# Weight quantization in pieces between attention slots instead of ahead of them, with two value buffers, split exponentials and per-block weight loads

## The chip, the cores and the metric

The program runs on the 8 NeuronCores of one Trainium2 chip. Every core runs the same instructions on its own data, and no core waits for another. The metric is the device time of one execution in microseconds (us), that of the slowest core; lower is better. All engines of a core (TensorE, VectorE, ScalarE, GpSimd, and SyncE, which here only issues DMAs) take their instructions strictly in the order in which they are written, and they meet only at semaphores.

## The reference

One transformer layer with x of shape (2, 8192, 1024): attention without projections (keys and queries are the same mean-centred, normalized x, 16 heads of 64), then a feed-forward network whose inputs and weights are rounded to small custom floats.

```python
x = x + attn(layernorm(x))
x = x + ffn(layernorm(x), w1, b1, w2, b2)
# attn, by head:
xc   = xh - mean(xh, over tokens)
corr = softmax(einsum('bthd,bThd->bhtT', xc, xc))
out  = einsum('bhtT,bThd->bthd', corr, xh)
# ffn, H = 4096; q(., e, m) rounds to e exponent and m mantissa bits:
h = relu(q(q(x,4,3) @ q(w1,4,3).T + q(b1,4,3), 5, 10))
y = q(q(h,4,3) @ q(w2,4,3).T + q(b2,4,3), 5, 10)
y = where(keep, y / 0.8, 0)          # fixed dropout mask
```

## The kernel before

Each core owns 2048 query tokens of one of the two batch entries and reads all 8192 keys of it. The code is one Python method, `P.emit`, run once for every engine: `self.op`, `self.opq` and `self.dma` put an instruction into the stream of the engine they name, `self.wait` puts a semaphore wait there. So the order of the calls is the order of the work on every engine, and nothing reorders it. `vop` is a VectorE instruction followed by a VectorE wait for its own completion.

The stages, in order:

1. Normalization: 64 token tiles of 128 are normalized on VectorE and stored as bf16 to the DRAM tensor Xn; eight transposing DMAs bring them back feature-major, VectorE subtracts the means, and they go to the DRAM tensor Kfm. The two biases are quantized.
2. Weight preparation, `w_prep` (called for w1, then for w2): a tile of 128 rows is loaded, quantized by `q43_tile` in slices of 1024 columns and stored to w1qn or w2qn. `q43_tile` is a chain that goes back and forth: two ScalarE activations (square, logarithm), 10 VectorE instructions, two ScalarE exponentials, 17 VectorE instructions. Its first ScalarE activation waits for all of VectorE's earlier work. After all tiles of a weight, transposing DMAs (L414) read it back column-wise into a staging buffer and GpSimd stores the buffer to w1qT or w2qT, one after the other (8 for w1, 32 for w2).
3. The main loop: four super-steps s = 0 to 3 of 512 queries, and a fifth pass s = 4. A super-step has eight slots p, one for each pair of heads. A slot loads the pair's keys (kch), then walks 64 key tiles kt. For each: two matmuls give the scores of the two heads (L560, L565, the two halves of a two-bank PSUM tile megaAB), one ScalarE exponential takes both (L572, etAB), and two matmuls with the values vsl accumulate ndA and ndB (L588, L593). TensorE's order is: scores of kt, then values of kt-1. megaAB and etAB have two buffers and vsl has four; one DMA loads the values of both heads of a tile. After the 64 tiles ScalarE copies the sums out (L607 to L613), VectorE takes two reciprocals (L618, L619), TensorE broadcasts them, VectorE scales and adds the residual.
4. In the slots of s = 1 to 3, behind the attention part, stand five units of the feed-forward network of super-step s-1 (`emit_ffn_unit`): 32 "hj" units (weight tile w1t, eight matmuls, then the chain `qh_tile` on VectorE and ScalarE) and eight "dj" units (weight tile w2t, 32 matmuls, `qy_tile`, mask, residual, store). s = 4 holds the last 40 units. w1t and w2t have two buffers, and each is filled by one DMA.
5. At the end of every super-step there is a second normalization, with a `q43_tile` of 512 columns for each of eight chunks, the xq phase.

Of the kernel before, what the change touches and what calls it, by code (L numbers as in the profile page):

```python
# [7 lines left out]
F32 = mybir.dt.float32  # L8
# [70 lines left out]
class P:  # L79

    def __init__(self, nc, cfg, t, eng_name, eng):
# [13 lines left out]
        self.vsl_free = [0, 0, 0, 0]  # L95
# [26 lines left out]
        self.hq_ready = 0  # L122

# [167 lines left out]
    def emit(self):  # L291
# [5 lines left out]
        id_ld = self.dma("sync", t["ident"], t["identin"], sem="l_id")  # L297
# [3 lines left out]
        for par in range(4):  # L301
# [4 lines left out]
        self.op("gpsimd", "gp", lambda e: e.memset(t["onesbf"], 1.0))  # L306
# [5 lines left out]
        self.wait("tensor", "l_id", id_ld)  # L312
# [69 lines left out]
        def w_prep(wsrc, nat, dst, nrow_tiles, ncols, stage, stage_sem):  # L382
            if cfg.NCH * SW >= 4096:
                WQ = 1024
                wbufs = (t["attnN"][:, 0:WQ], t["attnN"][:, WQ:2 * WQ],
                         t["attnN"][:, 2 * WQ:3 * WQ], t["attnN"][:, 3 * WQ:4 * WQ])
            else:
                WQ = SW
                wbufs = None
            for j in range(nrow_tiles):  # L390
                par = j % 2
                wb = t["wbuf"][par][:, 0:ncols]
                self.wait("sync", "dve", self.wbuf_done[par])
                ldv = self.dma("sync", wb, wsrc[j * 128:(j + 1) * 128, :],
                               sem=f"l_wb{par}")
                self.wait("vector", f"l_wb{par}", ldv)
                self.wait("scalar", f"l_wb{par}", ldv)
                self.wait("vector", "s_tr0", self.tr_store[0])
                for sl in range(ncols // WQ):
                    self.q43_tile(wb[:, sl * WQ:(sl + 1) * WQ],  # L400
                                  t["wq"][:, sl * WQ:(sl + 1) * WQ], WQ, 3,
                                  bufs=wbufs)
                self.wbuf_done[par] = self.cnt["dve"]
                self.wait("gpsimd", "dve", self.wbuf_done[par])
                self.wait("gpsimd", "s_tr0", self.tr_store[0])
                self.tr_store[0] = self.dma(
                    "gpsimd", nat[j * 128:(j + 1) * 128, :],
                    t["wq"][:, 0:ncols], sem="s_tr0")
            nat_done = self.cnt["s_tr0"]
            for ch in range(ncols // 128):  # L410
# [504 lines left out]
```

How the kernel before makes its waits and increments, by code:

```python
    def wait(self, engname, sem, val):  # L131
        if self.on(engname) and val > 0:
            self.eng.wait_ge(self.sems[sem], val)
# [1 line left out]
    def dma(self, q, out, in_, sem="ld"):  # L135
        v = self.bump(sem, 16)
        if self.on(q):
            self.eng.dma_start(out=out, in_=in_).then_inc(self.sems[sem], 16)
        return v
# [1 line left out]
    def op(self, engname, sem, fn):  # L141
        v = self.bump(sem, 1)
        if self.on(engname):
            fn(self.eng).then_inc(self.sems[sem], 1)
        return v
# [145 lines left out]
    def emit(self):  # L291
# [58 lines left out]
                t["xnc"][par], sem=f"s_vt{par}")  # L350
        p0_vt = [self.cnt["s_vt0"], self.cnt["s_vt1"]]
        for ch in range(cfg.NCH):
            par = ch % 2
            self.wait("sync", "s_vt0", p0_vt[0])
            self.wait("sync", "s_vt1", p0_vt[1])
            self.wait("sync", f"s_kc{par}", self.kb_done[par])
            if self.on("sync"):
                self.eng.dma_start_transpose(
                    t["kch"][par], t["Xn"][:, ch * 128:(ch + 1) * 128]
                ).then_inc(self.sems[f"l_kc{par}"], 16)
            ldv = self.bump(f"l_kc{par}", 16)
            self.wait("vector", f"l_kc{par}", ldv)
            self.vop(lambda e, par=par: e.reduce_sum(
# [18 lines left out]
        def w_prep(wsrc, nat, dst, nrow_tiles, ncols, stage, stage_sem):  # L382
# [32 lines left out]
                        stage[:, 0:nrow_tiles * 128],  # L415
                        nat[:, ch * 128:(ch + 1) * 128]
                    ).then_inc(self.sems[stage_sem], 16)
                sld = self.bump(stage_sem, 16)
```

## Time and profile before

| | |
|---|---|
| median of 3 runs | 10872.88 us (10862.23 to 10875.64) |
| the profiled execution | 10856.4 us, its span on the slowest core 10854.9 us |
| spans of the 8 cores | 10813.1 to 10854.9 us, granted clock 0.788 to 0.790 |
| TensorE matmul busy | 2751.5 us (25%) |
| VectorE busy | 5743.6 us (53%) |
| ScalarE busy | 3083.4 us (28%) |
| chain that ended last | VectorE 51%, ScalarE 18%, TensorE 12%, issue 11%, DMA 7% |

The span is the time from the first to the last instruction of a core; the run's own time is 1.5 us more. Busy time is the sum of an engine's instruction times. "Issue" in the chain is time in which the engine waited for nothing that the profile shows. The granted clock is the share of TensorE's full 2.4 GHz that it was given. None of the engines is busy more than 53% of the span: what bounds the kernel is the order in which they wait for each other, so the stages have to be read one by one.

### The profile page before, as it was taken

How to read it: one execution, taken by the hardware profiler on the slowest of the kernel's cores; microseconds unless marked ns; L12 is line 12 of the kernel's file. 1: busy time of each engine (PE TensorE's matmuls, PEld its weight loads, DVE VectorE, ACT ScalarE, POOL GpSimd, SP SyncE). 2: the span in 40 equal slices, each digit the busy share in tenths (PEclk: the TensorE clock that was granted, in tenths of full speed). 3: DMA queues.
4: the chain of work that ended last, by engine and by line, in shares of the span. 5: the costliest groups of instructions: out<-in, count | busy, mean ns of one | idle time of the engine just before them, and what ended most of it. 6: DMA issues, size and time to landing. Idle time of an engine off the chain costs nothing.

```text
span 10854.9 us, 59871 instructions; the slowest of 8 cores (10813.1 to 10854.9 us)
## 1 busy us (share of the span) xinstructions
PE 2751.5 (25%) x10512; PEld 750.3 (7%) x10512; DVE 5743.6 (53%) x8314; ACT 3083.4 (28%) x3217; POOL 100.4 (1%) x209
## 2 busy tenths in 40 slices
PE   0000000000016632433342243344224324421112
PEld 0000000000001100110110011011001001100001
DVE  7667774777700035445435544543554554357775
ACT  0011110111127743433441343344135334410001
POOL 0000000000000000000000000000000000000000
PEclk9999999999999976776776677677667767755556
DMA  4520002000022210110121011012101101200001
GB/s 117 143 68 23 20 23 85 23 23 23 10 79 49 49 32 22 27 38 22 25 50 33 22 27 38 22 25 49 33 22 28 37 22 26 49 23 10 11 18 38
DMA packets 1004821, 402.50 MB, mean 37 GB/s; under 512 B 961456, under 2 KB 965552, under 8 KB 996272
## 3 DMA queue, kind: packets, MB, share of 16 engines
q1 hardware_dynamic: 988208, 323.18, 13.1%
q0 software_dynamic: 16256, 75.51, 1.8%
q8 instruction: 109, 1.79, 0.1%
q14 instruction: 248, 2.03, 0.1%
HBM read 289.46 MB, written 75.50 MB: 34 GB/s over the span
## 4 chain that ended last, share of the span: by engine, by line
DVE 51%; ACT 18%; PE 12%; issue 11%; DMA 7%; DVEq 2%; ACTq 0%; SPq 0%; POOLq 0%; POOL 0%
ACT etAB L572 11%; DVE attnN L160 7%; DVE qb L160 5%; DVE qa L160 4%; DVE attnN L159 4%; PE ndA L588 4%; DVE qd L159 3%; PE megaAB L560 3%; PE ndB L593 2%; DVE qe L159 2%; DVEq L133 2%; DMA out_fm<-ych 2%; DMA w1qn<-hq 1%; DVE Drec L618 1%; DVE Drec L619 1%
## 5 line engine op out<-in xcount | busy, mean ns | idle before, releaser
L572 ACT ACTIVATE etAB<-megaAB,cpool 128x1024 bf16<-128x1024 f32 x2048 | 2214.3, 1111 | 638.4 <-PE megaAB L565 606.0
L560 PE MATMUL megaAB<-qfq,kch 64*128 64x512 bf16 x2048 | 814.5, 401 | 3239.0 <-DMA kch<-Kfm 3239.0
L618 DVE RECIPROCAL Drec<-Dall 1x512 f32<-1x512 f32 x32 | 106.9, 3341 | 2568.0 <-ACT Dall L613 2568.0
L588 PE MATMUL ndA<-etAB,vsl 128*65 128x512 bf16 x2048 | 797.0, 389 | 2234.4 <-DVE qc L237 1036.8
L565 PE MATMUL megaAB<-qfq,kch 64*128 64x512 bf16 x2048 | 814.7, 401 | 0.0
L593 PE MATMUL ndB<-etAB,vsl 128*65 128x512 bf16 x2048 | 798.2, 390 | 0.0
L450 PE MATMUL ffnps<-xq,w1t 128*128 128x512 bf16 x896 | 351.3, 559 | 1621.4 <-DVE qa L213 1393.4
L160 DVE SCALAR_TENSOR_TENSOR attnN<-attnN 128x1024 f32<-128x1024 f32 x576 | 705.7, 1225 | 60.6 <-DVE attnN L159 0.9
L218 ACT ACTIVATE qb<-qa 128x512 f32<-128x512 f32 x128 | 80.5, 629 | 1923.8 <-DVE qa L213 1923.8
L160 DVE SCALAR_TENSOR_TENSOR qb<-qd,qb 128x512 f32<-128x512 f32 (+1 forms) x806 | 554.9, 688 | 86.5 <-DVE qd L159 3.2
L560 PEld LDWEIGHTS megaAB<-qfq,kch 64*128 64x128 bf16 x2048 | 188.5, 93 | 4125.2 <-issue 4125.2
L159 DVE TENSOR_SCALAR attnN<-attnN 128x1024 f32<-128x1024 f32 x576 | 399.9, 694 | 62.6 <-DVE attnN L185 0.9
L588 PEld LDWEIGHTS ndA<-etAB,vsl 128*65 128x65 bf16 x2048 | 223.6, 109 | 2818.0 <-issue 2818.0
L484 PE MATMUL ffnps<-hq,w2t 128*128 128x512 bf16 x992 | 274.9, 446 | 521.2 <-DMA w2t<-w2qT 290.6
L230 ACT ACTIVATE qb<-qc,cpool 128x512 f32<-128x512 f32 x128 | 104.0, 813 | 1003.6 <-DVE qc L227 1003.6
L159 DVE TENSOR_SCALAR qd<-qb 128x512 f32<-128x512 f32 (+1 forms) x806 | 342.8, 425 | 87.3 <-DVE qb L160 1.4
L160 DVE SCALAR_TENSOR_TENSOR qa<-qe,qa 128x512 f32<-128x512 f32 x512 | 354.5, 692 | 55.5 <-DVE qe L159 2.8
L190 ACT ACTIVATE attnN<-attnN,cpool 128x1024 f32<-128x1024 f32 x64 | 79.4, 1240 | 786.1 <-DVE attnN L187 786.1
L159 DVE TENSOR_SCALAR qe<-qa 128x512 f32<-128x512 f32 x512 | 218.7, 427 | 55.0 <-DVE qa L160 0.9
L182 DVE TENSOR_SCALAR attnN<-attnN 128x1024 f32<-128x1024 f32 x64 | 44.4, 694 | 384.1 <-ACT attnN L177 160.4
L450 PEld LDWEIGHTS ffnps<-xq,w1t 128*128 128x128 bf16 x896 | 107.4, 128 | 1876.0 <-issue 1856.5
L593 PEld LDWEIGHTS ndB<-etAB,vsl 128*65 128x65 bf16 x2048 | 226.5, 111 | 0.0
(143 smaller groups left out, 4384.3 us busy)
## 6 DMA issues: line engine op xcount, KB each, us to landing
kch<-Kfm SPq DMA_DIRECT2D x32, 2048.0 KB, 8.3
vsl<-Xn SPq DMA_DIRECT2D x2048, 32.0 KB, 1.9
xbuf<-x_tok SPq DMA_DIRECT2D x64, 512.0 KB, 4.3
w1t<-w1qT SPq DMA_DIRECT2D x128, 256.0 KB, 3.0
w2t<-w2qT SPq DMA_DIRECT2D x32, 1024.0 KB, 8.0
Xn<-xnc POOLq DMA_DIRECT2D x64, 256.0 KB, 4.5
Kfm<-kch POOLq DMA_DIRECT2D x8, 2048.0 KB, 9.4
attnR<-w SPq DMA_DIRECT2D x16, 512.0 KB, 4.0
```

Source lines behind the costliest of these rows:

```text
L133: self.eng.wait_ge(self.sems[sem], val)
L159: self.vop(lambda e, c=c: e.tensor_scalar(b_ap, z_ap, c, None, ALU.is_ge))
L160: self.vop(lambda e, c=c: e.scalar_tensor_tensor(z_ap, b_ap, -c, z_ap, ALU.mult, ALU.add))
L450: self.opq("tensor", lambda e, ch=ch, mpar=mpar: e.matmul(t["ffnps"][mpar], t["w1t"][mpar][:, ch * 128:(ch + 1) * 128], t["xq"][:, ch * SW ...
L484: self.opq("tensor", lambda e, k=k, mpar=mpar: e.matmul(t["ffnps"][mpar], t["w2t"][mpar][:, k * 128:(k + 1) * 128], t["hq"][:, k * SW:(k + ...
L560: e.matmul(t["megaAB"][kpar][:, 0:SW], t["kch"][par][0:64, kt * 128:(kt + 1) * 128], t["qf"][0:64, p * SW:(p + 1) * SW], start=True, stop= ...
L565: e.matmul(t["megaAB"][kpar][:, SW:2 * SW], t["kch"][par][64:128, kt * 128:(kt + 1) * 128], t["qf"][64:128, p * SW:(p + 1) * SW], start=Tr ...
L572: self.op("scalar", "act", lambda e, kpar=kpar: e.activation(t["etAB"][kpar], t["megaAB"][kpar], AF.Exp, bias=cp[:, 3:4], scale=1.0))
L588: pvpar=pvpar: e.matmul(t["ndA"], t["vsl"][pvpar][:, 0:65], t["etAB"][pkpar][:, 0:SW], start=(pkt == 0), stop=(pkt == cfg.NKT - 1)))
L593: pvpar=pvpar: e.matmul(t["ndB"], t["vsl"][pvpar][:, 65:130], t["etAB"][pkpar][:, SW:2 * SW], start=(pkt == 0), stop=(pkt == cfg.NKT - 1)))
L618: self.vop(lambda e, h0=h0: e.reciprocal(t["Drec"][h0], t["Dall"][h0]))
L619: self.vop(lambda e, h1=h1: e.reciprocal(t["Drec"][h1], t["Dall"][h1]))
```

## The change

Stage 2 is gone as a stage. The same quantization is cut into 128 units, 64 that quantize (`wj`: 128 rows by 1024 columns, now in two slices of 512 with the common buffers qa to qd) and 64 that transpose (`wtr`: 1024 rows by 128 columns, with two staging buffers), in eight groups of 8 `wj` and then 8 `wtr`. They stand in a list from which `pump_prep` takes 10 at the end of each slot of s = 0 (80 in all) and 8 at the end of each slot of s = 1 until the list is empty, which is after slot 5. Beside that:

- vsl has two buffers instead of four, and the values of the two heads of a tile come by two DMAs instead of one;
- megaAB and etAB are split into A and B tiles, and one exponential over 1024 columns becomes two over 512; the next matmuls still wait for the second;
- w1t is loaded by 8 DMAs of one 128-by-128 block each instead of one DMA, w2t by 32;
- the weight tiles have their own load buffers (wbN, two), the unused identity matrix and its load are gone.

```diff
-        def w_prep(wsrc, nat, dst, nrow_tiles, ncols, stage, stage_sem):
...
+        def emit_prep_unit(u):
+            if u[0] == "wj":
+                _, src, nat, row0, col0, ncol, last = u
+                par = self.prep_par
+                self.prep_par ^= 1
+                wb = t["wbN"][par][:, 0:ncol]
+                self.wait("sync", "dve", self.wbN_done[par])
+                ldv = self.dma("sync", wb,
+                               src[row0:row0 + 128, col0:col0 + ncol],
+                               sem=f"l_wb{par}")
+                self.wait("vector", f"l_wb{par}", ldv)
+                self.wait("scalar", f"l_wb{par}", ldv)
+                self.wait("vector", f"s_nat{par}", self.nat_mark[par])
...
+                for sl in range(ncol // SW):
+                    self.q43_tile(wb[:, sl * SW:(sl + 1) * SW],
+                                  t["xnc"][par][:, sl * SW:(sl + 1) * SW],
+                                  SW, 3)
+                self.wbN_done[par] = self.cnt["dve"]
+                self.wait("gpsimd", "dve", self.wbN_done[par])
+                self.nat_mark[par] = self.dma(
+                    "gpsimd", nat[row0:row0 + 128, col0:col0 + ncol],
+                    t["xnc"][par][:, 0:ncol], sem=f"s_nat{par}")
+                self.wj_marks[last] = (self.cnt["s_nat0"], self.cnt["s_nat1"])
+            else:
+                _, nat, dst, ch, r0, nrow, dep = u
...
+                self.wait("sync", "s_nat0", g[0])
+                self.wait("sync", "s_nat1", g[1])
+                self.wait("sync", f"s_dst{spar}", self.stg_store[spar])
+                if self.on("sync"):
+                    self.eng.dma_start_transpose(
...
+                self.wait("gpsimd", f"l_tr{spar}", trl)
+                self.stg_store[spar] = self.dma(
+                    "gpsimd", dst[ch * 128:(ch + 1) * 128, r0:r0 + nrow],
+                    t["stg"][spar][:, 0:nrow], sem=f"s_dst{spar}")
...
-                w1_ld = self.dma(
-                    "sync", t["w1t3"][mpar],
-                    t["w1qTr"][:, :, hj * 128:(hj + 1) * 128],
-                    sem=f"l_w1{mpar}")
+                for ch in range(cfg.NCH):
+                    self.dma("sync", t["w1t"][mpar][:, ch * 128:(ch + 1) * 128],
+                             t["w1qT"][ch * 128:(ch + 1) * 128,
+                                       hj * 128:(hj + 1) * 128],
+                             sem=f"l_w1{mpar}")
...
+                for k in range(cfg.NHJ):
+                    self.dma("sync", t["w2t"][mpar][:, k * 128:(k + 1) * 128],
...
-                            self.wait("sync", "pe", self.vsl_free[vpar])
-                            ldvs = self.dma(
-                                "sync", t["vsl3"][vpar][:, :, 0:64],
...
+                            self.wait("sync", "pe", self.vsl_free[kpar])
+                            self.dma("sync", t["vsl"][kpar][:, 0:64],
...
+                            ldvs = self.dma("sync", t["vsl"][kpar][:, 65:129],
...
-                            self.op("scalar", "act", lambda e, kpar=kpar: e.activation(
-                                t["etAB"][kpar], t["megaAB"][kpar], AF.Exp,
+                            self.op("scalar", "act", lambda e, kpar=kpar: e.activation(
+                                t["etA"][kpar], t["megaA"][kpar], AF.Exp,
+                                bias=cp[:, 3:4], scale=1.0))
+                            self.op("scalar", "act", lambda e, kpar=kpar: e.activation(
+                                t["etB"][kpar], t["megaB"][kpar], AF.Exp,
                                 bias=cp[:, 3:4], scale=1.0))
...
                     if s > 0:
                         for u in units[p * per_slot:(p + 1) * per_slot]:
                             emit_ffn_unit(s - 1, u[0], u[1])
+                    pump_prep(10 if s == 0 else 8)
```

SyncE, from the end of the weight preparation into the first two slots of s = 0, before (attnR and sqch are load buffers for the weights, w the weights; xN counts equal instructions in a row):

```order
L138 DMA sqch<-w 128x4096
L414 DMA_TRANSPOSE w1t<-w2qn 128x1024 x32
L138 DMA qfq<-Kfm 128x512 x8
L138 DMA kch<-Kfm 128x8192
L138 DMA vsl<-Xn 128x2x64 x64
L138 DMA xoch<-x_own 128x512
L138 DMA kch<-Kfm 128x8192
```

The same engine now, from the bias loads into slot 1 (wbN is the new load buffer, stg the staging buffer of the transposes):

```order
L146 DMA b2q<-b2f 128x8
L146 DMA qfq<-Kfm 128x512 x8
L146 DMA kch<-Kfm 128x8192
L146 DMA vsl<-Xn 128x64 x128
L146 DMA xoch<-x_own 128x512
L146 DMA wbN<-w 128x1024 x8
L427 DMA_TRANSPOSE stg<-w1qn 128x1024 x2
L146 DMA kch<-Kfm 128x8192
L146 DMA vsl<-Xn 128x64 x128
L146 DMA xoch<-x_own 128x512
L427 DMA_TRANSPOSE stg<-w1qn 128x1024 x6
L146 DMA wbN<-w 128x1024 x4
```

The first slot follows the bias loads directly, each slot issues 128 value loads, and a slot's key load stands behind the weight loads and transposes of the slot before.

ScalarE at the end of slot 0 of s = 0, before:

```order
L572 ACTIVATE etAB<-megaAB,cpool 128x1024 x64
L607 COPY attnN<-ndA 64x512
L609 COPY attnN<-ndB 64x512
L611 COPY Dall<-ndA 1x512
L613 COPY Dall<-ndB 1x512
L572 ACTIVATE etAB<-megaAB,cpool 128x1024 x64
```

ScalarE at the same place now (the last four rows are the first slice of a weight unit; seven more units follow before the next slot's exponentials):

```order
L615 ACTIVATE etA1<-megaA1,cpool 128x512
L618 ACTIVATE etB1<-megaB1,cpool 128x512
L650 COPY attnN<-ndA 64x512
L652 COPY attnN<-ndB 64x512
L654 COPY Dall<-ndA 1x512
L656 COPY Dall<-ndB 1x512
L182 ACTIVATE qa<-wbN0 128x512
L185 ACTIVATE qb<-qa,cpool 128x512
L198 ACTIVATE qb<-qc,cpool 128x512
L200 ACTIVATE qd<-qc,cpool 128x512
```

The quantization's activations stand between the exponentials of one slot and those of the next, on the same engine.

## Rows read from the trace of the kernel before

**Rows 1.** Windows by stage: busy us (count) per engine, clock, DMA share, GB/s.

```profile
613.00:1838.00 1225.00, 0.00 (x0) 0.00 (x0) 820.83 (x865) 146.36 (x128) 21.00 (x39) 1.00 0.11 32
1838.00:3188.00 1350.00, 0.00 (x0) 0.00 (x0) 820.72 (x864) 146.37 (x128) 22.05 (x41) 1.00 0.11 35
3188.00:3930.00 742.00, 501.35 (x2080) 124.56 (x2080) 63.19 (x31) 569.56 (x544) 0.00 (x0) 0.92 0.22 50
```

**Rows 2.** Timeline, ScalarE: end of an hj unit, then the next slot (s = 1).

```profile
4346.73 0.80 ACT L232 ACTIVATE qd<-qc,cpool 128x512 f32<-128x512 f32 x1
4347.56 2.12 ACT L572 ACTIVATE etAB<-megaAB,cpool 128x1024 bf16<-128x1024 f32 x2
```

**Rows 3.** Timeline, ScalarE and VectorE: one slice of 512 in the xq phase.

```profile
3967.04 0.63 ACT L174 ACTIVATE qa<-attnN 128x512 f32<-128x512 f32 x1 [8.99 <-DVE attnN L728]
3971.52 0.43 DVE L159 TENSOR_SCALAR qd<-qb 128x512 f32<-128x512 f32 x1
3972.84 0.43 DVE L159 TENSOR_SCALAR qd<-qb 128x512 f32<-128x512 f32 x1
3977.91 0.69 DVE L196 TENSOR_TENSOR qa<-attnN,qb 128x512 f32<-128x512 f32 x1 [1.72 <-ACT qd L192]
3989.34 0.69 DVE L728 TENSOR_TENSOR attnN<-attnN,ffnps 128x512 f32<-128x512 f32 x1
3990.12 0.63 ACT L174 ACTIVATE qa<-attnN 128x512 f32<-128x512 f32 x1 [12.31 <-DVE attnN L728]
```

**Rows 4.** DMA issues: out, in, engine, count, KB each, median us to landing.

```profile
vsl<-Xn SPq DMA_DIRECT2D x2048, 32.0 KB, 1.9
w1qn<-hq POOLq DMA_DIRECT2D x32, 256.0 KB, 4.1
w2qT<-w1t POOLq DMA_DIRECT2D x32, 256.0 KB, 2.3
w1t<-w2qn SPq DMA_TRANSPOSE x32, 3.2
```

**Rows 5.** Chain at the start of s = 0 (start us, us, what): queued issues, a key load.

```profile
3177.68 0.43 SPq L138
3178.11 0.04 issue
3178.63 9.36 DMA kch<-Kfm
3187.99 0.24 issue
```

**Rows 6.** The same chain, two key tiles of slot 1.

```profile
3299.70 1.12 ACT etAB L572
...
3301.07 0.38 PE ndA L588
3301.44 0.22 PE ndB L593
...
3302.14 1.12 ACT etAB L572
```

**Rows 7.** Timeline, SyncE, the value load behind that ndB.

```profile
3301.74 0.37 SPq L138 DMA_DIRECT2D vsl<-Xn  x1
```

**Rows 8.** Timeline, ScalarE: slot 1 of s = 0, its first exponential and first copy.

```profile
3281.45 1.11 ACT L572 ACTIVATE etAB<-megaAB,cpool 128x1024 bf16<-128x1024 f32 x1 [9.70 <-PE megaAB L565]
3361.90 0.58 ACT L607 COPY attnN<-ndA 64x512 f32<-64x512 f32 x1 [0.99 <-PE ndB L593]
```

**Rows 9.** Timeline, dj units: matmuls behind a w2t load, and the VectorE instruction that needs them.

```profile
10680.00 8.66 PE L484 MATMUL ffnps<-hq,w2t 128*128 128x512 bf16 x31 [19.17 <-DMA w2t<-w2qT]
10704.59 0.75 DVE L261 TENSOR_SCALAR qa<-ffnps,b2q 128x512 f32<-128x512 f32 x1 [7.88 <-DMA out_fm<-ych]
```

**Rows 10.** Timeline, start of s = 0, TensorE at its lower clock.

```profile
3190.30 0.61 PE L588 MATMUL ndA<-etAB,vsl 128*65 128x512 bf16 x1 [1.03 <-ACT etAB L572]
3190.71 0.63 PE L593 MATMUL ndB<-etAB,vsl 128*65 128x512 bf16 x1
```

More of the change, by code:

```diff
@@ L300, in emit @@
                 cp[:, j:j + 1], val))
-        for par in range(4):
+        for par in range(2):
             self.op("gpsimd", "gp", lambda e, par=par: e.memset(
@@ L397, in w_prep @@
                 self.wait("scalar", f"l_wb{par}", ldv)
[L398 to L410, printed above, removed]
-                self.wait("sync", "s_tr0", nat_done)
-                self.wait("sync", "s_tr1", self.tr_store[1])
+                self.wait("vector", f"s_nat{par}", self.nat_mark[par])
+                self.wait("vector", f"s_vt{par}", self.vt_store[par])
@@ new lines, in emit @@
+        prep_q = []
+        wid = 0
+        for qq in range(ntr1):
+            for j in range(8 * qq, min(8 * qq + 8, cfg.NHJ)):
+                prep_q.append(("wj", t["w1"], t["w1qn"], j * 128, 0, cfg.D,
+                               wid))
+                wid += 1
+            for ch in range(cfg.D // 128):
+                prep_q.append(("wtr", t["w1qn"], t["w1qT"], ch, qq * 1024,
+                               min(1024, cfg.NHJ * 128), wid - 1))
+        nq2 = cfg.HF // cfg.D
+        for q in range(nq2):
+            for j in range(cfg.NCH):
+                prep_q.append(("wj", t["w2"], t["w2qn"], j * 128, q * cfg.D,
+                               cfg.D, wid))
+                wid += 1
+            for ch in range(8 * q, 8 * q + 8):
+                prep_q.append(("wtr", t["w2qn"], t["w2qT"], ch, 0, cfg.D,
+                               wid - 1))
@@ L432, in emit_ffn_unit, with pump_prep @@
+        self.prep_q = prep_q
+        self.prep_i = 0
+        def pump_prep(kmax):
+            n = 0
+            while self.prep_i < len(self.prep_q) and n < kmax:
+                emit_prep_unit(self.prep_q[self.prep_i])
+                self.prep_i += 1
+                n += 1
         def emit_ffn_unit(fs, kind, idx):
@@ L801, in build_program @@
         t["hq"] = sb("hq", [128, max(cfg.NHJ * SW, HF)], BF16)
-        t["wq"] = t["hq"][:, 0:HF]
+        t["wbN"] = [sb(f"wbN{i}", [128, D], F32) for i in range(2)]
+        t["stg"] = [sb(f"stg{i}", [128, 1024], BF16) for i in range(2)]
         dall = sb("Dall", [1, 2 * SW], F32)
```

143 lines of the change are left out of this document (60 added, 83 removed).

## The prediction

> **What bounds the kernel now.** I read the windows by stage first. From 613 to 3188 us TensorE does nothing, and VectorE is busy for 821 us in each of the two windows [rows 1]: the weight preparation, 2575 us in all. From 3188 to 3930 (super-step 0, attention alone) it is the other way round: TensorE 501 us and ScalarE 570 us of 742, VectorE only 63. That looks like an invitation to lay the one beside the other. The second view says whether it can be accepted: the timeline of ScalarE where an attention slot follows a unit of the feed-forward network. The unit's last activation starts at 4346.73 and takes 0.80 us, and the next slot's first exponential starts at 4347.56, at once [rows 2]. ScalarE is the engine both kinds of work share, in written order. All four activations of a quantization slice must be through before the exponentials behind them start, and the third and fourth wait for VectorE. So the two kinds of work follow each other; only what VectorE does after the last activation lies beside the next slot.
>
> The third view is the chain of waits within a slot. Two key tiles take 2.44 us (3299.70 to 3302.14): an exponential of 1.12, the two value matmuls ndA and ndB, the scores two tiles on, and the next such exponential [rows 6]. Value loads don't appear in it. Their loop is: ndB ends at 3301.66, SyncE issues the freed buffer's load at 3301.74 [rows 6, 7], it lands 1.9 us later [rows 4], and with four buffers it is wanted four tiles (4.9 us) later. A slot's loop, from the first exponential to the first copy, is 3281.45 to 3361.90, 80.45 us [rows 8]. There are 32 slots of 64 tiles.
>
> **The sum, part by part.** All against the profiled execution: span 10854.9 us, its own time 10856.4, which is 16 us below the median of the runs shown.
>
> *The stage that goes.* Attention starts at 3188; the preparation began at 613 [rows 1]. In the new order the query and key loads stand right behind the bias loads. Bias work still runs until 613 while the last key store lands; eight issues of 0.47 us (0.43 and 0.04) and a key load of 9.4 [rows 5] then put the first scores near 618. That removes 2570 us.
>
> *The quantization that comes back.* A slice of 512 is seen in the xq phase: 3967.04 to 3990.12, 23.08 us. It holds one instruction that the weights don't have (L728, 3989.34 to 3990.12, 0.78) and one more level of the ladder (3971.52 to 3972.84, 1.32), so a weight slice is 20.98 us [rows 3]. The 64 units have 128 slices: 2685 us. This alone is more than the whole stage was, since 512 columns pay the fixed part of 27 instructions twice. 40 units fall in s = 0, 24 in s = 1.
>
> *What overlaps.* The tail of a slice, from L196 (3977.91) to 3989.34, is 11.4 us [rows 3]. In s = 0 the slots 1, 3, 4 and 6 end in a weight unit, so four tails lie beside the next slot: 46 us off. In s = 1 slots 0, 2 and 4 end so, but there the tail of an hj unit was hidden before, whose code has 20 VectorE instructions behind the last activation against 17: some 4 us more, so I add 13 us.
>
> *Transposes.* There are 64. With two staging buffers a pair costs 3.2 + 2.3 [rows 4] and some 0.5 of waiting, 3 us each. In s = 1 SyncE issues them while VectorE still works on feed-forward units, and after slot 7 of s = 0 beside the xq phase: nothing. At the ends of slots 0, 2 and 5 of s = 0 they stand ahead of the next key load, so SyncE waits for the last store (4.1), for all but two of the 2, 6 and 4 transposes, and then the key load (9.4) lands: 14, 26, 20, with waits about 65 us. At the heads of pumps in slots 1 and 4 (6 and 8 transposes before the first weight load) some 10 us show. Together 75.
>
> *The value loads, the largest term.* With two buffers the load for tile kt+2 starts when ndB of kt ends, and ndA of kt+2 needs it. The loop: 0.08 to the issue [rows 6, 7]; 0.47 to the second of the two issues [rows 5]; its landing; 0.24 from landing to the matmul [rows 5]; 0.38 + 0.22 for the pair [rows 6]. The trace has no 16 KB load. From below, the load could cost nothing. From above I take the next slower transfer, 2.3 us [rows 4]. The nearest row is the 32 KB load's 1.9, and I take 1.8 for half of it. The sum is 3.19 us for two tiles against 2.44: 0.375 us a tile, over 62 tiles (the first two are loaded ahead) and 32 slots 744. At each slot's start, while TensorE has its lower clock, the loop was already longer, so I take 720. The ends: 0 and (3.69 - 2.44)/2 x 62 x 32 = 1240.
> The Trainium skill (DMA: Bandwidth & Descriptors, "Anatomy of one DMA") gives, for the GpSimd path, a fixed cost of about 2.0 us whatever the size. The 1.9 us of 32 KB agrees [rows 4]; by the Trainium skill's figure the half load would land at 2.0, and this term would be 0.1 us a tile (200 us) larger.
>
> *Two exponentials.* ScalarE takes 0.58 for a copy of 512 columns [rows 8] and 1.12 for the exponential of 1024 [rows 6]; a pair would be about 1.18. That is 2.4 us for two tiles, under 3.19: hidden by the value loads. If they were not the bound, 0.06 for two tiles, 60 us in all.
>
> *w1t and w2t.* 8 issues are 3.8 us and 32 are 15. In a dj unit the matmuls now start at 10680.00, end at 10688.7, and VectorE wants them at 10704.59: 15.9 us of cover [rows 9]. 31 more issues are 14.6 us. hj units have far more cover. I add 5 us; without that cover it would be 32 x 14.6 = 467. Splitting the score tiles, the memsets and the identity load: nothing, all on engines that wait there anyway.
>
> Sum: -2570 + 2685 - 46 + 13 + 75 + 720 + 5 = +882. Span 11737, time 11738; I say 11740, 8% slower.
>
> **Rivals.**
> - *The loads stay hidden.* If a 16 KB load lands in under 1 us, the chain remains ScalarE's and the term is 60 instead of 720: 11080. For it: half the data. Against it: a load of 32 KB takes 1.9 us and a store of 256 KB only 2.3 [rows 4], so most of it does not depend on size.
> - *The clock falls too.* TensorE had 0.92 of its clock over the attention of s = 0 [rows 1], and its first tiles ran at the lower level (matmuls of 0.61 and 0.63, ndA 3190.30 to ndB's end 3191.34, 1.04 for the pair instead of 0.60 [rows 10]). In the new loop the matmuls of a tile stand in 1.6 us instead of 1.22, so the engine is sparser. If it stays at 1.2 GHz, the pair adds 0.44 in two tiles, 0.22 x 64 x 32 = 450: 12190. Against it: the new loop is still far denser than the feed-forward units. The Trainium skill (TensorE: Matmul & The Clock Gate, "The HAM clock gate") says that the throttled state is the default and that activity releases it. The clock in rows 1 agrees, but no row has this density.
> - *The work does lie side by side, and it is not slower.* VectorE has 679 us free in s = 0 [rows 1]. If the weight units of a pump ran beside the next slot's loop, each of 11 slots that follow weight work would be hidden, about 103 us each: -1133 + 46 - 13, giving 10638. It decides from 80 us hidden in each slot. Rows 2 speak against it: the next exponentials stand behind the last activation, which ends 11.4 us before the unit does.
>
> **How the numbers follow.** The forecast, value loads bound at 0.25 to 0.5 us a tile, has 0.71; its own range is 11450 to 12000. Loads hidden 0.12 (11080), clock falls, wholly or in part, 0.12 (to 12190), side by side 0.04, and 0.01 for a gain and a loss that cancel. The range 11150 to 12150 leaves out the hidden loads, the overlap and the end of the clock's case, about 2 in 10. A measurement of this kernel tells 0.2% from no change. Only the side-by-side case is faster: 0.04. No case ends within 0.2% except by chance: 0.01. Slower: 0.95.
>
> **What would show it.** Right: no stretch without TensorE after 620 us; in s = 0 slots about 350 us longer for eight weight units; before ndA the idle time is released by the load vsl<-Xn, and two tiles take about 3.2 us; SyncE issues 4096 value loads; a slot's loop takes 103 us. ScalarE's exponentials 0.58 each. Wrong: ndA still waits for the exponential and two tiles take 2.5 us (loads hidden); value matmuls of 0.6 us through a whole slot (clock); exponentials between the quantization's VectorE instructions (side by side). If w2t were the mistake, TensorE's dj matmuls would end after VectorE wants them, in 32 places.

## The result, and the profile after

The changed kernel takes 11826.67 us (median of 8 runs, 11796.62 to 11839.63), the kernel before 10861.74 (8 runs beside it). The ratio is 1.0885, with a 95% interval of 1.0873 to 1.0897: 965 us slower, where 882 were forecast.

The page of the changed kernel, on its slowest core (5): engines, TensorE's clock over 40 slices, the chain that ended last, and the value loads' row of the DMA issues.

```profile
span 11827.8 us, 72677 instructions; the slowest of 8 cores (11722.1 to 11827.8 us)
PE 3122.5 (26%) x10512; PEld 786.9 (7%) x10512; DVE 6019.3 (51%) x10042; ACT 3490.1 (30%) x5521; POOL 126.6 (1%) x252
...
PEclk9966665666656575665666667666766666675556
...
DVE 48%; DMA 16%; PE 11%; issue 10%; ACT 10%; SPq 4%; DVEq 2%; ACTq 0%; POOL 0%; POOLq 0%
DMA vsl<-Xn 13%; DVE qa L168 8%; DVE qb L168 7%; DVE qd L167 4%; PE ndA L634 4%; SPq L146 4%; DVE qb L167 3%; PE ndB L637 3%; ACT etA L615 2%; DVEq L141 2%; DVE qe L167 2%; PE ffnps L526 1%; ACT qd L200 1%; ACT qb L185 1%; DVE qc L195 1%
...
vsl<-Xn SPq DMA_DIRECT2D x4096, 16.0 KB, 1.7
```

The chain's make-up has changed: the value load, which the page of the kernel before doesn't list in its chain, now holds 13% of the span, and SyncE's issues (SPq L146) 4%. The clock's digits are 5 to 7 from the third slice on. Before, TensorE did nothing for 3188 us at a shown clock of 1.00, so the mean clocks of the two spans (0.65 and 0.79) can't be compared.

The windows of the changed kernel, by stage: start:end, length, then busy us (count) for TensorE, its weight loads, VectorE, ScalarE and GpSimd, the clock, the DMA share and GB/s. The second is s = 0 but for its end, the third the 204 us that end it, the last is s = 4.

```profile
0.00:601.00 601.00, 0.00 (x0) 0.00 (x0) 411.69 (x500) 40.70 (x135) 39.80 (x92) 1.00 0.52 141
601.00:3320.00 2719.00, 585.51 (x2080) 133.01 (x2080) 1271.46 (x2226) 883.38 (x1378) 38.84 (x72) 0.61 0.13 31
3320.00:3524.00 204.00, 19.70 (x40) 3.87 (x40) 134.45 (x238) 25.95 (x37) 4.32 (x8) 0.54 0.13 37
10830.00:11828.00 998.00, 181.79 (x512) 60.77 (x512) 711.48 (x1227) 91.66 (x128) 4.32 (x8) 0.57 0.09 21
```

The two windows of preparation [rows 1] are gone and the attention starts at 611 us, 2577 earlier. But s = 0 with its units now lasts until 3522.4, where the stage and s = 0 together ended at 4139.4 (the first exponential of s = 1 in either trace). The 617 us that this gains are lost again in s = 1 to 3, and 973 more, which is the difference of the two spans. It is booked as follows. The slot loops (first exponential to first copy, 32 of them) summed to 2583 us before, 80.7 each, and sum to 3419 on this core, 106.8 each: +836. The last pass is 22 us shorter (998 for 1020). What is left, 159, is the preparation and what surrounds it. The +836 is that of the slowest core, which sets the time: before, the loops of the eight cores summed to 2581 to 2588 us, now to 3327 to 3419, so the same term is some +745 on the fastest.

The warm loop that replaces [rows 6, 7]. The chain of the changed kernel in slot loops (start us, us, what):

```profile
3562.93 0.38 PE ndA L634
3563.30 0.23 PE ndB L637
3563.53 0.02 issue
3563.55 0.02 SPq L141
3563.57 0.03 issue
3563.59 0.33 SPq L146
3563.92 0.05 issue
3563.97 1.73 DMA vsl<-Xn
3565.70 0.14 issue
3565.84 0.38 PE ndA L634
```

No exponential is in it. It goes from the value matmuls to the issue of the second load, through its landing, and back to ndA: 2.91 us for two tiles where it was 2.44. That is the loop of the forecast. Each piece is a little shorter than there: 0.44 from ndB's end to the landing's start (forecast 0.55), 1.73 (1.8), 0.14 (0.24).

ScalarE at the end of a weight unit, answering [rows 2] in this kernel, and then two slices of 512, the first starting at 732.32, the second at 753.27, for [rows 3]:

```profile
3521.61 0.80 ACT L200 ACTIVATE qd<-qc,cpool 128x512 f32<-128x512 f32 x1
3522.44 0.69 ACT L615 ACTIVATE etA<-megaA,cpool 128x512 bf16<-128x512 f32 x1
3523.02 0.68 ACT L618 ACTIVATE etB<-megaB,cpool 128x512 bf16<-128x512 f32 x1
```

```profile
732.32 0.63 ACT L182 ACTIVATE qa<-wbN 128x512 f32<-128x512 f32 x1 [10.75 <-DVE attnR L685]
753.27 0.63 ACT L182 ACTIVATE qa<-wbN 128x512 f32<-128x512 f32 x1 [11.52 <-DVE xnc L209]
774.58 0.63 ACT L182 ACTIVATE qa<-wbN 128x512 f32<-128x512 f32 x1 [11.52 <-DVE xnc L209]
```

The exponentials again stand behind the last activation of the quantization and start 0.03 us after it. The slices take 20.95 and 21.31 us (forecast 20.98), and in each ScalarE waits for VectorE twice: 11.5 us ahead of its first activation (the rows) and 6.5 to 7 ahead of its third. A pair of exponentials takes 1.27 us (0.58 from start to start, then 0.68) where 1.18 were taken.

### The profile page after: what moved, and what is told of

Its sections match the earlier page's. It is cut to its first block, busy times and chain, and to the rows that moved or that the text cites. A ratio compares the mean times of both kernels' runs of the same rounds, so it can differ in the third digit from the quotient of the medians.

```text
span 11827.8 us, 72677 instructions; the slowest of 8 cores (11722.1 to 11827.8 us)
## 1 busy us (share of the span) xinstructions
PE 3122.5 (26%) x10512; PEld 786.9 (7%) x10512; DVE 6019.3 (51%) x10042; ACT 3490.1 (30%) x5521; POOL 126.6 (1%) x252
## 4 chain that ended last, share of the span: by engine, by line
DVE 48%; DMA 16%; PE 11%; issue 10%; ACT 10%; SPq 4%; DVEq 2%; ACTq 0%; POOL 0%; POOLq 0%
DMA vsl<-Xn 13%; DVE qa L168 8%; DVE qb L168 7%; DVE qd L167 4%; PE ndA L634 4%; SPq L146 4%; DVE qb L167 3%; PE ndB L637 3%; ACT etA L615 2%; DVEq L141 2%; DVE qe L167 2%; PE ffnps L526 1%; ACT qd L200 1%; ACT qb L185 1%; DVE qc L195 1%
## 5 line engine op out<-in xcount | busy, mean ns | idle before, releaser
L603 PE MATMUL megaA<-qfq,kch 64*128 64x512 bf16 x2048 | 928.9, 457 | 3053.1 <-DMA kch<-Kfm 3053.1
L634 PE MATMUL ndA<-etA,vsl 128*65 128x512 bf16 x2048 | 925.6, 452 | 2982.5 <-DVE qc L245 862.6
L615 ACT ACTIVATE etA<-megaA,cpool 128x512 bf16<-128x512 f32 x2048 | 1407.1, 687 | 938.7 <-PE megaB L608 922.5
L618 ACT ACTIVATE etB<-megaB,cpool 128x512 bf16<-128x512 f32 x2048 | 1397.0, 682 | 0.0
L637 PE MATMUL ndB<-etB,vsl 128*65 128x512 bf16 x2048 | 933.8, 456 | 0.0
L608 PE MATMUL megaB<-qfq,kch 64*128 64x512 bf16 x2048 | 930.5, 457 | 0.0
L168 DVE SCALAR_TENSOR_TENSOR qb<-qd,qb 128x512 f32<-128x512 f32 (+1 forms) x1190 | 820.7, 690 | 125.8 <-DVE qd L167 2.3
L168 DVE SCALAR_TENSOR_TENSOR qa<-qb,qa 128x512 f32<-128x512 f32 (+1 forms) x972 | 666.6, 686 | 104.9 <-DVE qb L167 4.6
L167 DVE TENSOR_SCALAR qb<-qa 128x512 f32<-128x512 f32 (+1 forms) x972 | 412.2, 424 | 104.1 <-DVE qa L168 0.9
L637 PEld LDWEIGHTS ndB<-etB,vsl 128*65 128x65 bf16 x2048 | 252.1, 123 | 0.2 <-issue 0.2
```

The costliest lines, as they stand in the source:

```text
L167: self.vop(lambda e, c=c: e.tensor_scalar(b_ap, z_ap, c, None, ALU.is_ge))
L168: self.vop(lambda e, c=c: e.scalar_tensor_tensor(z_ap, b_ap, -c, z_ap, ALU.mult, ALU.add))
L603: e.matmul(t["megaA"][kpar], t["kch"][par][0:64, kt * 128:(kt + 1) * 128], t["qf"][0:64, p * SW:(p + 1) * SW], start=True, stop=True, tile ...
L608: e.matmul(t["megaB"][kpar], t["kch"][par][64:128, kt * 128:(kt + 1) * 128], t["qf"][64:128, p * SW:(p + 1) * SW], start=True, stop=True, ...
L615: self.op("scalar", "act", lambda e, kpar=kpar: e.activation(t["etA"][kpar], t["megaA"][kpar], AF.Exp, bias=cp[:, 3:4], scale=1.0))
L618: self.op("scalar", "act", lambda e, kpar=kpar: e.activation(t["etB"][kpar], t["megaB"][kpar], AF.Exp, bias=cp[:, 3:4], scale=1.0))
```

## The experiments

In the first two sets each part of the change is made alone or taken away. The kernel before ran at 10859.71 us beside the first four and at 10856.40 beside the next four.

**a1_2buf_2loads: the value part alone.**

```diff
-                            vpar = kt % 4
+                            vpar = kt % 2
-                            ldvs = self.dma("sync", t["vsl3"][vpar][:, :, 0:64], ...
+                            self.dma("sync", t["vsl"][vpar][:, 0:64], ...
+                            ldvs = self.dma("sync", t["vsl"][vpar][:, 65:129], ...
```

Expected: 

> The kernel before with the value part of the change alone: two vsl buffers and two loads per key tile. Theory (the value-load loop bounds the slots: the load of tile kt+2 starts when ndB of kt ends): a slot's loop grows from 80.5 us to about 104 us, 32 slots, so about 750 us more than before, 11610, with ndA released by the load. Rival (the split exponentials, which ScalarE now does in 0.58 + 0.68 = 1.27 us instead of 1.11, are the longer chain): little of the growth is here, under 300 us more, below 11150.

Measured: 11699.91 us, ratio 1.0772 (1.0754 to 1.0790): +840. The slot loops of its slowest core, 7, sum to 3407 us, those of its fastest to 3320. TensorE's waits of this run (engine, line, waited for: us in total, times, longest):

```profile
PE ndA L591 <- DMA vsl<-Xn: 1106.0, 1527, 3.8
```

So the value part alone costs 840 us, with the preparation and the exponentials as they were.

**a2_4buf_2loads: two loads, but four buffers.** As above with `vpar = kt % 4` kept.

Expected: 

> The kernel before with two loads per key tile but still four buffers. Theory: each load has four tiles (4.9 us) to land and needs about 2.5 us, so nothing changes: within 20 us of before. Rival (the number of issues costs: SyncE issues twice as many DMAs, 0.94 us of issue per tile against 1.22): if they crowd SyncE or its queue, the loop grows to well over 82 us and the kernel is over 100 us slower.

Measured: 10865.99 us, ratio 1.0003 (0.9993 to 1.0012). The wait is nearly gone:

```profile
PE ndA L591 <- ACT etAB L575: 546.7, 1234, 1.4
...
PE ndA L591 <- DMA vsl<-Xn: 9.1, 15, 1.5
```

4096 loads of 16 KB instead of 2048 of 32 KB cost nothing, as long as they are asked for four tiles ahead.

**a3_2buf_1load: two buffers, one load.**

```diff
-                            vpar = kt % 4
+                            vpar = kt % 2
```

Expected: 

> The kernel before with two vsl buffers and one load per key tile. Theory: the loop is 0.08 + 1.9 + 0.24 + 0.60 = 2.82 us for two tiles instead of 2.44, 0.19 a tile, about 375 us more than before, 11240; the second issue (0.47 us for two tiles) is worth the other 375 us or so of the run with two loads. Rival (the clock, which falls as soon as the loop is sparser, is what costs): this run is then nearly as slow as the one with two loads, over 11400, with value matmuls of 0.6 us through most of its slots.

Measured: 11253.41 us, ratio 1.0359 (1.0344 to 1.0375): +394. Its chain, two key tiles in slot loops at the full clock:

```profile
5561.40 0.38 PE ndA L588
5561.78 0.23 PE ndB L593
5562.01 0.02 issue
5562.02 0.02 SPq L133
5562.04 0.03 issue
5562.07 1.75 DMA vsl<-Xn
5563.82 0.14 issue
5563.95 0.38 PE ndA L588
```

2.55 us, and on the mean of the tiles at the full clock 2.74, against 3.10 in a1. Between ndB's end and the landing stand 0.06 us here and 0.44 in the changed kernel: with one load the transfer starts with its issue, with two the second issue (0.33 and its 0.05) is also on the loop. The loads' size hardly matters (1.8 us against 1.9 in the two pages), so the price of the two loads is that issue: 3.10 - 2.74 = 0.36 us for two tiles, and only where the loop is closed. Over 1984 tiles that is 357 of the 422 us by which the loops of the two slowest cores differ (2985 and 3407). The rest goes with the clock: 14% of the ndA matmuls took over 0.5 us here, 28% in a1. The parts do not add: two loads +6, two buffers +394, both +840.

**a4_after_4buf_1load: the changed kernel with the value part undone.** The diff of a1 backwards; wbN shares the two xbuf buffers to make room.

Expected: 

> The changed kernel with the value part undone: four vsl buffers, one load per tile (the weight load buffers share xbuf's memory for the room). Theory: the slot loops fall from about 106 us to 81 to 83, and the kernel from 11827 to about 11030 (before + about 140 for the preparation + about 60 for the split exponentials). Rival (the preparation between the slots is what costs, by cold starts or blocked queues): it stays above 11400.

Measured: 11153.12 us, ratio 1.0271 (1.0256 to 1.0286). Loops of 85.5 us. So undoing the value part gives back 674 us, not 840, because the two short exponentials come out from under it (b2 below has their price alone):

```profile
PE ndA L632 <- ACT etB L616: 1013.6, 1919, 65.5
```

**b1_slices512: the stage of before, in slices of 512.**

```diff
-                WQ = 1024
-                wbufs = (t["attnN"][:, 0:WQ], ...
+                WQ = SW
+                wbufs = None
```

Expected: 

> The kernel before with the weight preparation in its old place but in slices of 512 columns instead of 1024. Theory (the preparation costs more in the changed kernel because of the slice size): a unit of 128 x 1024 goes from 35.7 us to about 42, 64 units, so about 400 us more, 11270. Rival (slices of 512 cost about the same and the changed kernel's preparation is longer for its place between the slots): under 100 us more.

Measured: 11457.62 us, ratio 1.0553 (1.0537 to 1.0568): +601, more than expected. ScalarE, three slices of the w1 part:

```profile
1286.89 0.63 ACT L174 ACTIVATE qa<-sqch 128x512 f32<-128x512 f32 x1 [11.52 <-DVE hq L201]
...
1311.02 0.63 ACT L174 ACTIVATE qa<-sqch 128x512 f32<-128x512 f32 x1 [11.52 <-DVE hq L201]
...
1331.97 0.63 ACT L174 ACTIVATE qa<-attnR 128x512 f32<-128x512 f32 x1 [11.52 <-DVE hq L201]
```

The second slice is 20.95 us. The first, 24.13, holds 3.2 us more of waiting for the store of the row buffer, of which this stage has one. Slices of 512 cost 41.9 us for a row of 1024. Before, a slice of 1024 took 33.33 us where no store held it up:

```profile
2805.31 1.06 ACT L174 ACTIVATE attnN<-attnR 128x1024 f32<-128x1024 f32 x1 [18.46 <-DVE hq L201]
2838.64 1.06 ACT L174 ACTIVATE attnN<-sqch 128x1024 f32<-128x1024 f32 x1 [18.46 <-DVE hq L201]
```

So the narrower slice costs 8.6 us a unit, 548 over 64 units (d1's expectation reckoned with 33.75, 8.2 and 522). From the first slice to the first exponential this run took 588 us more than the kernel before. Most of the 40 above the 548 lie in the rows of w1, where a unit went from 35.7 to 45.1 us. The wait for the store itself is no longer than it was; here is VectorE's in this run, then before:

```profile
DVE qb L182 <- DMA w1qn<-hq: 149.5, 31, 5.1
```

```profile
DVE attnN L182 <- DMA w1qn<-hq: 149.3, 31, 5.0
```

The expectation fell short because it compared the 35.7 us of a unit that holds this wait with the 41.9 of one that doesn't. The changed kernel, with its two buffers, has no such wait in its slices.

**b2_split_exp: the split score tiles and exponentials alone.**

```diff
-                            self.op("scalar", "act", lambda e, kpar=kpar: e.activation(
-                                t["etAB"][kpar], t["megaAB"][kpar], AF.Exp,
+                                t["etA"][kpar], t["megaA"][kpar], AF.Exp, ...
+                                t["etB"][kpar], t["megaB"][kpar], AF.Exp, ...
```

Expected: 

> The kernel before with the score tiles split and two exponentials of 512 per key tile. Theory: two exponentials take 1.27 us instead of 1.11 and stand in the chain exponential, value matmuls, scores, exponential; two tiles take about 2.6 us instead of 2.44, a slot's loop 85.5 us instead of 80.5, 160 us more in all, 11020. Rival (they cost what I forecast, 60 us): 10920. The difference between the two is also what is hidden in the changed kernel by its value loads.

Measured: 11054.29 us, ratio 1.0181 (1.0166 to 1.0196): +198. The two groups of exponentials (busy, mean ns), here and in the changed kernel's first row below them:

```profile
L572 ACT ACTIVATE etA<-megaA,cpool 128x512 bf16<-128x512 f32 x2048 | 1407.9, 687 | 510.0 <-PE megaB L565 478.9
```

```profile
L615 ACT ACTIVATE etA<-megaA,cpool 128x512 bf16<-128x512 f32 x2048 | 1407.1, 687 | 938.7 <-PE megaB L608 922.5
```

Both are 687 ns. Where the exponentials bound the loop, two tiles take 2.59 us instead of 2.44 to 2.465, which over 62 tiles and 32 slots is 120 to 150 us by medians; the loops of the run grew by 160. Between the loops it took 16 us more and behind them 6, and on its slowest core the attention started 20 us later (3208.9 for 3188.9), which makes the 202 us between the two spans; this start is a point that differs by 35 us between the cores of the kernel before. In the changed kernel the same exponentials wait longer for scores than they did (939 against 510) and cost nothing on their own.

**b3_block_loads: w1t and w2t by blocks of 32 KB alone.**

```diff
-                w2_ld = self.dma("sync", t["w2t3"][mpar], ...
+                for k in range(cfg.NHJ):
+                    self.dma("sync", t["w2t"][mpar][:, k * 128:(k + 1) * 128], ...
```

Expected: 

> The kernel before with w1t and w2t loaded block by block (8 and 32 DMAs). Theory: the output store lands in 3 instead of 7 us because it no longer shares the DMA engines with one burst of w2t, so the last eight dj units take about 22 us instead of 25 each, about 22 us less in the fifth pass; in the slots of s = 1 to 3 the 15 us of issue ahead of the first dj units takes the gain back: 10 to 30 us less in all, 10840. Rival (the issues cost, as I forecast): 5 us or more slower.

Measured: 10813.35 us, ratio 0.9958 (0.9941 to 0.9974): 43 us faster, against every expectation. VectorE's wait for the store of out_fm, first before, then this run, then the changed kernel:

```profile
DVE qa L261 <- DMA out_fm<-ych: 184.2, 25, 10.2
```

```profile
DVE qa L261 <- DMA out_fm<-ych: 82.9, 15, 10.3
```

```profile
DVE qa L269 <- DMA out_fm<-ych: 79.2, 15, 10.3
```

A dj unit's first VectorE instruction waits for the store of the unit before [rows 9]. That store was issued while one 1 MB load filled w2t, and landed after a median of 6.7 us; with the load cut into 32 issues (15.5 us in all where nothing stands between them) it lands after 3.0. The last two stores of the kernel before, with no w2t load left beside them, landed after 2.6 and 2.5 us. The expected gain in the last pass (22 us) came, and the loss expected in s = 1 to 3 did not: over all cores the stretch behind the last loop is some 24 us shorter and the stretches between the loops some 20.

**b4_pump_alone: only the preparation is moved**, in slices of 512 as in the changed kernel; the other edits are left out and wbN shares xbuf.

Expected: 

> The changed kernel with everything undone but the move of the weight preparation between the slots (four vsl buffers with one load, one exponential, single w1t and w2t loads; slices of 512 stay; the weight load buffers share xbuf's memory). Theory: the move is worth the saved stage (2577) less the slices of 512 (2685) and the exposed transposes, about 150 us slower than before, 11010. Rival (laid between the slots the preparation overlaps attention, and only the other edits lose time): 10700 or less.

Measured: 11020.26 us, ratio 1.0148 (1.0133 to 1.0163): +164. The same parts of the forecast (stage, slices, tails, transposes) come to +157. The rival (overlap with the attention) is out. With a1 and b3 the single parts sum to 164 + 840 - 43 = 961, and the whole change measured 965: the parts that share no loop add up. The split exponentials (b2) share the value loads' loop, and add nothing to it.

The next four runs go on from there; the kernel before ran at 10869.27 us beside the first three and at 10862.48 beside the last.

**a6_scores_twice: what the clock depends on.**

```diff
+                            for _rep in range(2):
                                 self.opq("tensor", ... e.matmul(t["megaAB"][kpar][:, 0:SW], ...
```

Expected: 

> The kernel before with two vsl buffers and two value loads a tile (that alone ran at 11,700 us), and the score matmul of the even heads' half issued twice per key tile, the second over the first with the same result. Its transposing loads of the keys and the weights are plain loads of as many bytes, so neither is transposed here; that touches the stages ahead of the attention and not the slot loops, which are what is read. What is asked is what the clock depends on. Without the repeat the slot loops of a core took 3,407 us, and 21% of the key tiles ran at the low clock, at 3.79 us for two tiles against 3.10 at the full one. Theory A (the clock falls because TensorE has too little to do while it waits for the value tiles): the repeat fills part of that wait, the share of low tiles falls to a few per cent, and the loops by up to 0.35 x 0.2 x 1,984 = 140 us to about 3,270, if the repeat (0.39 us) lies beside the landing of 1.7 us. Theory B (the clock does not depend on it): the share stays near 21% and the loops near 3,400. Rival (the repeat lies on the path, between the value matmuls and the next score matmuls): up to 0.39 us a tile, so loops of up to 4,180 and a period at the full clock of up to 3.9 us.

Measured: 11700.30 us, ratio 1.0768 (1.0752 to 1.0784). The kernel leaves out the transposes of keys and weights, so its results are not the layer's, and the time as a whole says nothing: that it equals a1's is chance. Of the loops, two cores each were counted over all key tiles: without the repeat 26% and 20% of the tiles were at the low clock (the expectation had 21% for the first of them, which was too low), with it 17% and 16%. Two tiles at the full clock take 3.16 instead of 3.10, at the low one 4.19 instead of 3.78. The repeat is hidden at the full clock and costs 0.4 us at the low one, so the loops grow (3462 and 3429 against 3407 and 3320). The share falls, but not to a few per cent: neither theory holds as it was put. All eight cores agree: of the ndA matmuls 22 to 30% took over 0.5 us in a1 and 14 to 19% here. TensorE's work per tile has a part in the clock, and what else has isn't settled.

**d1_moved_1024: the preparation moved, in slices of 1024, with TensorE's transposes.**

```diff
+                self.q43_tile(wb, t["xnc"][par], cfg.D, 3,
+                              bufs=[t["attnN"][:, i * 1024:(i + 1) * 1024]
+                                    for i in range(4)])
+            for ch in range(8):   # transposes, then one copy to stg and one store
+                e.matmul(t["megaAB"][par][:, ch * 128:(ch + 1) * 128],
+                         src[:, ch * 128:(ch + 1) * 128], t["ident"], ...
```

Expected: 

> The preparation of the weights moved between the slots, as in the run that moved it alone (11,020 us), but with each unit's row quantised in one slice of 1024, whose temporaries are the quarters of attnN, which is idle there; and keys and weights are transposed by TensorE (eight products with a unit matrix into a score buffer, one copy by ScalarE, one store) in place of a store, a transposing load and a store. Theory (the move costs nothing by itself; the halved slices did): a slice of 512 took 20.95 us, 41.9 a unit, against 33.75 for a unit in one slice of 1024, 8.2 us a unit, 522 us over 64 units; each unit adds a copy and eight short products ahead of the next unit's first ScalarE operation, about 2.5 us, 160 us; the eight key chunks lose the wait for the transposing load, 22 us a chunk to 12, 80 us. So 11,020 - 522 + 160 - 80 = about 10,580 us, ratio 0.975 (0.96 to 0.985). First rival (the move itself costs the time): 10,900 or more, ratio at or over 1.00. Second rival (the stores in rows of 256 bytes are slow, and the units wait for them): over 10,800.

Measured: 10631.80 us, ratio 0.9784 (0.9770 to 0.9799), inside the theory's range. A unit is 35.55 us from one start to the next, its copy among it:

```profile
680.09 1.06 ACT L182 ACTIVATE attnN<-xbuf 128x1024 f32<-128x1024 f32 x1 [10.76 <-DVE attnR L670]
...
714.74 1.01 ACT L335 CAST stg<-megaAB 128x1024 bf16<-128x1024 f32 x1 [19.77 <-PE megaAB L323]
715.64 1.06 ACT L182 ACTIVATE attnN<-xbuf 128x1024 f32<-128x1024 f32 x1
```

The move is not the loss: with wide slices and these transposes it is a gain of 2%. It doesn't follow how much of that is the slices and how much the transposes, since both were changed, and no run has the one without the other. The run is 388 us below b4, less than the 522 reckoned for the slices alone; 33 of the 388 lie ahead of the attention (first exponential at 585.8 us, b4's at 619.1), where the keys are now transposed by TensorE.

**e1_beside_the_loops: the side work inside the loops.** Every chain (weights, second normalization, hj, dj, the slot's end) is a generator that stops ahead of each ScalarE or TensorE step. After each exponential the emitter lets it go on if VectorE is reckoned to be through by then. attnN shrinks to two buffers of 512, qa to qd grow to 1024. The wide slices and TensorE's transposes are those of d1. The weight tiles of the hj and dj units are loaded two units ahead and their matmuls issued one ahead; that part wasn't run by itself.

```diff
+                            self.T += 1.22        # a key tile on ScalarE
+                            pump()
+        def pump():
+            n = 0
+            while n < 6 and self.V <= self.T + 0.6:
+                if self.tail is not None:
+                    adv("tail")
+                elif self.main is not None:
+                    adv("main")
```

Expected: 

> The run beside it, with the side work put into the slot loops: the quantising of the weights, the second normalisation, the hj and dj units and each slot's own end are issued piece by piece behind the exponentials of the key tiles, each piece where VectorE is reckoned to have finished the one before it; vsl keeps four buffers and one load a tile. Theory (VectorE's work, not the sum of the two, sets the time): VectorE's chain is about 540 us ahead of the attention, 64 units of about 36, four passes of about 190 for the normalisation and about 1,000 for the hj and dj units, 10% more where its ScalarE steps queue behind exponentials, and 32 slot ends of 8: 540 + 2,300 + 760 + 4,250 + 260 = about 8,100 us, ratio 0.75 (7,600 to 8,900). Rival (the pieces that ScalarE and TensorE must do in between stall the exponentials, so that the loops stretch by what is saved): 9,500 or more. Rival (no gain because the loops were on the path anyway and the side work stretches by contention): 10,400 or more.

Measured: 8729.91 us, ratio 0.8033 (0.8020 to 0.8047), inside the theory's range and 1902 us below d1. The value matmuls waited for their loads again, in few and long waits:

```profile
PE ndA L876 <- DMA vsl<-Xn: 551.2, 46, 25.3
```

The profile's SyncE rows name the cause: behind a value load of 1134 us the next issue, of weight rows, is at 1160.84, and value loads follow it at 1161.28. VectorE's instruction that frees the buffer of those weight rows ends at 1160.78.

```profile
1119.87 14.95 SPq L153 DMA_DIRECT2D vsl<-Xn  x10
1160.84 0.34 SPq L153 DMA_DIRECT2D xbuf<-w  x1
1161.28 7.64 SPq L153 DMA_DIRECT2D vsl<-Xn  x7
```

```profile
1159.55 1.23 DVE L225 SCALAR_TENSOR_TENSOR xnc<-qc,qd 128x1024 bf16<-128x1024 f32 x1
```

SyncE had come to a wait for VectorE, in front of a load that nobody needed yet, with the loads that everybody needed behind it.

**e2_beside_tuned: the same, with the loads of the next weight rows and of the mask, and the wait for the store of ych, issued later.** The reckoned clocks of both engines (T, V) start at zero ahead of the slots, and the first matmuls of the hj and dj units come one piece later.

```diff
-                if n + 1 not in self.wb_ld:
-                    load_w(n + 1)
...
+                    if y == "in" and n + 1 not in self.wb_ld:
+                        load_w(n + 1)
...
-                self.wait("vector", "s_out", self.ych_store)
+                    if y == "mid":
+                        self.wait("vector", "s_out", self.ych_store)
+        self.T = self.V = 0.0
```

Expected: 

> The run before it (8,730 us) with what its profile showed as held-up queues. Three loads (the next weight rows, the mask) stood on SyncE behind a wait for VectorE, up to 25 us with the value tiles queued behind them (value matmuls idle 551 us for them); they are issued a piece later. The first slots started their pieces late, since the reckoned clock of VectorE began 340 us ahead of ScalarE's. Each dj unit waited for the store of ych ahead of its first VectorE operation (187 us); it waits now ahead of its last. Theory (these are what VectorE's idle time is made of): VectorE waited 629 us for the second activation of a weight unit, of which some 6 us a unit are its own; 629 - 98 x 2.5 = about 380 us come back, 187 of the stores, and 50 of the first slots: 8,730 - 380 - 187 - 50 = about 8,110 us, ratio 0.747. Rival (VectorE's waits only move, to the exponentials ahead of its ScalarE steps): 8,500 us or more.

Measured: 8077.62 us, ratio 0.7436 (0.7424 to 0.7449), the fastest of all, where 8110 were expected. What each of the edits gave wasn't separated. The same wait, and the engines of the page:

```profile
PE ndA L881 <- DMA vsl<-Xn: 75.5, 30, 5.4
```

```profile
PE 3017.3 (37%) x11444; PEld 853.2 (11%) x11536; DVE 5756.2 (71%) x8322; ACT 3196.4 (40%) x3409; POOL 179.7 (2%) x256
```

VectorE's busy time is what it was before the change (5743.6 us), in a span that is a quarter shorter: 71% instead of 53%.

## Why the prediction was right

The forecast was +882 us and 11740; measured were +965 and 11826.67, inside the likeliest case's own range. The mechanism was the one forecast: no overlap with the attention, dearer slices, and slots bound by the landing of the value loads. That the sum came so close is in part luck: the value loads were put 116 to 120 us too low, w1t and w2t 48 too high. Point by point:

- *The stage that goes*: -2577 for -2570. *The slices that come back*: 20.95 and 21.31 us for 20.98. *The whole preparation part*, +157, was measured alone at +164 (b4). That 512 columns pay the fixed part twice was right, and b1 prices it: 548 us. By these numbers it is the term that turned the move from a gain into a loss; d1, which also changed the transposes, agrees but doesn't show it by itself.
- *Not side by side*: ScalarE's next exponential starts behind the last activation, as rows 2 had it. The rival with 0.04 didn't happen (b4). What decides is the order of issue: e1 and e2 show that the overlap is there to be had once that order is interleaved.
- *The value loads*, forecast +720, are +836 in the slot loops and +840 alone (a1). The loop's pieces were each put slightly too long (3.19 against 2.91 in the chain), but landings vary, and over tiles at the full clock the mean is 3.14. The clock made up the rest. Counted over the whole of core 5, the slowest, 580 of 1984 tiles (29%) were at the low clock, where two took 3.72; before, it was 40 tiles. That is (3.72 - 3.14)/2 x 580 = 168 us, an estimate: tiles at the edge between the two levels can be sorted either way, which moves it between 130 and 190. At the full clock throughout, the term would have been about (3.14 - 2.46)/2 x 1984 = 675, less than forecast. So the size was 16% off (on the fastest core, 745, 3%), and its make-up was another: the clock rival, put at 0.12 and "wholly or in part", came true in part. Two errors of opposite sign met in this term, a loop put too long and a clock put at full.
- The Trainium skill's fixed cost of a DMA (DMA: Bandwidth & Descriptors, "Anatomy of one DMA") is about 2.0 us for the GpSimd path. The forecast applied it to loads of SyncE, where by that figure the half load would have landed at 2.0. The row is 1.7, and 1.9 for the whole one [rows 4]. That the size hardly counts agrees; the figure is not this queue's.
- The forecast called its rows 1 an agreement with a clock that is low by default. They don't show that: their clock is 1.00 in two stretches in which TensorE did nothing. Rows 10 do: the first value matmuls, behind 3188 us without work, took 0.61 and 0.63 us, and those of [rows 6] 0.38.
- *The two exponentials*, hidden, as forecast; unhidden they were priced at 60 us and cost 198 (b2). The copy of 512 columns, 0.58, was the wrong row to take: an exponential of 512 takes 0.69, and the pair 1.27.
- *w1t and w2t*, forecast +5, is -43 alone (b3). This is the step that failed: it looked only at whether the matmuls still end in time. The row it rested on [rows 9] named the VectorE instruction's own wait, for the store of out_fm, and that was what the single load delayed.

Left open: what sets the share of tiles at the low clock. In a1's four runs the spans of the eight cores follow the clock: the fastest of the 32 had 11571.3 us at 0.778, the slowest 11704.8 at 0.763, on the same instructions, and the correlation is -0.92. Which of the two is the cause isn't shown: late landings make TensorE sparser, and a low clock makes the loop longer. A busier TensorE lowered the share only from 20 and 26% to 16 and 17% (a6).

## What to carry to other kernels

Ask of every load how far ahead it is asked for, not how large it is: halving the buffers closed a loop of issue, landing and use (+394 us), in which a second issue counted in full (+840 together), while with four buffers it cost nothing. Two kinds of work overlap only if the shared in-order engine (here ScalarE) has them interleaved in its own order, and moving one between pieces of the other gave back nothing but the tails. When work is interleaved, every queue is part of the order: a wait placed early on SyncE held up all the loads behind it, by up to 25 us (e1).

## What the runs showed of the hardware that was not expected

- The exponentials' cost by width: 1024 columns 1111 ns, 512 columns 687, so 0.83 ns a column and some 260 ns fixed. A pair takes 1.27 us from the first's start to the second's end, 0.15 more than the one it replaces.
- One load of 1 MB issued at once doubled the landing of a 256 KB store beside it (6.7 us against 3.0); the same bytes in 32 issues did not (b3).
- The same instructions on eight cores differed by up to 132 us within one run of a1 (11573.0 to 11704.8), along with the granted clock (0.775 and 0.763).
